# A conditioned attention and MLP block: order and row size of the first loads

### Which function is being tuned?

```python
def adaln(x, c):
    sc = silu(c)
    shift = sc @ shift_w.T + shift_b
    scale = clip(sc @ scale_w.T + scale_b + 1.0, 0.1, 10.0)
    norm = maximum(norm2(x, axis=-1, keepdims=True) * 256 ** -0.5, 1e-6)
    return x / norm * norm_w * scale[:, None, :] + shift[:, None, :]

x = x + attention(adaln(x, c), mask)   # 16 heads of 16, qkv and output projection, masked softmax
x = x + mlp(adaln(x, c))               # w1 to 2 * 1024, silu(x1) * x2, w2 back to 256
```

### What does the change do?

x is laid out on the host so that each partition's four tiles are one row of 4 KB in memory. The first group's x is loaded in two halves of two tiles, one on SyncE's queue and one on ScalarE's, each ahead of all else on its queue, and each with a semaphore of its own. The modulation's weights are split too: scale's half goes on ScalarE's queue and shift's half on SyncE's. SyncE then waits until scale's half has landed before it issues any other weights. On TensorE there are nine warming products in place of ten, and each half of the modulation waits for its own weights. On ScalarE the first split of weights moves behind the shift. On VectorE the mask steps, the clamp and the first two normalised tiles come ahead of the steps on scale.

```diff
@@ names and semaphores
-    x_v = x.rearrange("(g t p) c -> g p t c", g=GROUPS, t=TILES)
+        shift_w_loaded = sem("shift_w_loaded")
-        x_first_loaded, x_loaded, x_squared, x_powed = sem("x_first_loaded"), sem("x_loaded"), ...
+        x_first_loaded = [sem("x_first_loaded_0"), sem("x_first_loaded_1")]
@@ def wait_x(eng, g):
-                eng.wait_ge(x_first_loaded, 16)
+                eng.wait_ge(x_first_loaded[0], 16)
+                eng.wait_ge(x_first_loaded[1], 16)
@@ block.sync
-                    sp.dma_start(x1[:], x_v[0]).then_inc(x_first_loaded, 16)
+                    sp.dma_start(x1[:, 0:2], x[0][:, 0:2]).then_inc(x_first_loaded[0], 16)
...
-                sp.dma_start(x_in[:], x_v[g]).then_inc(x_loaded, 16)
+                sp.dma_start(x_in[:], x[g]).then_inc(x_loaded, 16)
...
             load_x(0)
+            sp.dma_start(mask_raw[row_tile(0), :], mask).then_inc(mask_first_loaded, 16)
             sp.dma_start(vec[:], vecs).then_inc(vec_loaded, 16)
-            sp.dma_start(mask_raw[row_tile(0), :], mask).then_inc(mask_first_loaded, 16)
+            sp.dma_start(mod_sb[:, 1], mod_w[:, 1]).then_inc(shift_w_loaded, 16)
+            sp.wait_ge(mod_loaded, 16)
             load_w(0)
             load_w(1)
             load_x(1)
@@ block.tensor, modulation
                 pe.wait_ge(cond_silu, 1)
-                pe.wait_ge(mod_loaded, 16)
                 for s in range(2):
+                    pe.wait_ge((mod_loaded, shift_w_loaded)[s], 16)
...
-            keep_warm(10)
+            keep_warm(9)
             modulation()
@@ block.scalar
+            act.dma_start(x1[:, 2:4], x[0][:, 2:4]).then_inc(x_first_loaded[1], 16)
             act.dma_start(cond[:], cond_t).then_inc(cond_loaded, 16)
-            act.dma_start(mod_sb, mod_w).then_inc(mod_loaded, 16)
+            act.dma_start(mod_sb[:, 0], mod_w[:, 0]).then_inc(mod_loaded, 16)
@@ x_squares
-                wait_x(act, g)
                 if not is0(g):
+                    wait_x(act, g)
...
                 for t in tiles:
+                    if is0(g):
+                        act.wait_ge(x_first_loaded[t // 2], 16)
@@ order on ScalarE
             x_squares(0)
-            qk_split_hi(0)
             x_norms(0, (2, 3))
             modulation_shift()
+            qk_split_hi(0)
             qk_split_hi(1)
             w_split_hi(1)
@@ order on VectorE
             cond_silu_()
+            masks()
+            x_clamp(0)
+            x_norms_first()
             dve.wait_ge(vec_loaded, 16)
             dve.tensor_scalar(scale_b1[:], vec[:, SCALE_B:SCALE_B + CK], 1.0, None, ALU.add).then_inc(mod_step, 1)
-            masks()
             modulation_scale()
-            x_clamp(0)
-            x_norms_first()
             modulation_norm()
@@ host
-        "x": np.asarray(x).reshape(BATCH * SEQ, C),
+        "x": np.asarray(x).reshape(GROUPS, TILES, P, C).transpose(0, 2, 1, 3),
```

More of the change, by code:

```diff
@@ L169, in block_kernel @@
         cond_silu, mod_done, heads_ready = sem("cond_silu"), sem("mod_done"), sem("heads_ready")
+        shift_w_loaded = sem("shift_w_loaded")
         zeroed = sem("zeroed")
         half_b1_ready, cond_tanh_done = sem("half_b1_ready"), sem("cond_tanh_done")
-        x_first_loaded, x_loaded, x_squared, x_powed = sem("x_first_loaded"), sem("x_loaded"), sem("x_squared"), sem("x_powed")
+        x_first_loaded = [sem("x_first_loaded_0"), sem("x_first_loaded_1")]
+        x_loaded, x_squared, x_powed = sem("x_loaded"), sem("x_squared"), sem("x_powed")
         x_inverted, x_normed, x_biased = sem("x_inverted"), sem("x_normed"), sem("x_biased")
```

### What did one profiled run look like?

The page is one execution under the profiler, slowest core; times in us unless marked ns, Lnnn a source line. Parts: engine busy times, 40 slices in busy tenths (PEclk is TensorE's granted clock), DMA queues, the critical chain, the costliest instruction groups (busy, mean ns, idle before and its releaser), DMA issues.

```text
span 262.8 us, 7071 instructions
## 1 busy us (share of the span) xinstructions
PE 256.2 (97%) x2980; PEld 217.3 (83%) x2980; DVE 186.6 (71%) x295; ACT 155.0 (59%) x314; POOL 98.4 (37%) x95
## 2 busy tenths in 40 slices
PE   7999899999999999999999999999999999999996
PEld 7979787887787879897878889897878889988895
DVE  5765877499889867546989786546988776266653
ACT  5637584658679673654588774654586753155440
POOL 1384376607565534124077415024065521130000
PEclk9979999999999999999999999999999999999999
DMA  6953200000200000003000001000000000100002
GB/s 224 364 146 120 84 4 5 2 2 0 82 2 1 2 0 17 28 22 100 2 2 0 2 0 39 4 22 21 4 2 0 2 0 22 60 0 2 0 0 80
DMA packets 6798, 9.69 MB, mean 37 GB/s; under 512 B 1008, under 2 KB 5360, under 8 KB 6768
## 3 DMA queue, kind: packets, MB, share of 16 engines
q1 hardware_dynamic: 6480, 8.70, 10.1%
q10 hardware_dynamic: 288, 0.56, 0.6%
HBM read 7.15 MB, written 2.10 MB: 35 GB/s over the span
## 4 chain that ended last, share of the span: by engine, by line
PE 90%; DVE 4%; ACT 3%; issue 1%; POOL 1%; DVEq 0%; POOLq 0%; ACTq 0%
PE ps_m L316 31%; PE ps_m L619 13%; PE ps_a L316 10%; PE ps_c L316 5%; PE ps_c L566 4%; PE ps_a L529 4%; PE ps_a L511 3%; PE ps_c L543 3%; PE ps_a L619 2%; PE ps_c L619 2%; PE ps_c L324 2%; PE ps_c L552 2%; PE ps_a L431 1%; PE ps_a L373 1%; PE ps_c L491 1%
## 5 line engine op out<-in xcount | busy, mean ns | idle before, releaser
L316 PE MATMUL ps_m<-h_hi,w_hi 128*128 128x512 f32 x116 | 49.7, 428 | 0.0
L316 PE MATMUL ps_m<-h_lo,w_hi 128*128 128x512 f32 x116 | 45.6, 393 | 0.0
L316 PE MATMUL ps_m<-h_hi,w_lo 128*128 128x512 f32 x116 | 45.5, 392 | 0.0
L930 ACT ACTIVATE g_hi<-gate 128x512 fp32r<-128x512 f32 x32 | 20.3, 636 | 36.5 <-DVE gate L1425 36.5
L1058 POOL TENSOR_TENSOR s_sb<-s_sb,s_max 128x1024 f32<-128x1024 f32 x12 | 23.5, 1955 | 28.8 <-DVE s_max L1376 28.8
L1417 DVE SCALAR_TENSOR_TENSOR gate<-ps_m,vec,gate 128x512 f32<-128x512 f32 x28 | 20.9, 747 | 13.0 <-PE ps_m L316 11.7
L1080 POOL TENSOR_TENSOR g_lo<-gate,g_hi 128x512 fp32r<-128x512 f32 x11 | 14.2, 1295 | 39.8 <-ACT g_hi L930 39.8
L619 PE MATMUL ps_m<-w_hi,g_hi 128*128 128x256 f32 x96 | 27.8, 289 | 0.0
L619 PE MATMUL ps_m<-w_lo,g_hi 128*128 128x256 f32 x96 | 27.0, 281 | 0.0
L619 PE MATMUL ps_m<-w_hi,g_lo 128*128 128x256 f32 x96 | 27.0, 281 | 0.0
L316 PEld LDWEIGHTS ps_m<-h_hi,w_hi 128*128 128x128 f32 x116 | 21.8, 188 | 5.7 <-issue 0.6
(11 more groups left out here) (188 smaller groups left out, 622.9 us busy)
## 6 DMA issues: line engine op xcount, KB each, us to landing
out<-y SPq DMA_DIRECT2D x16, 128.0 KB, 1.7
x_in<-x SPq DMA_DIRECT2D x3, 512.0 KB, 3.9
gate<-weights SPq DMA_DIRECT2D x2, 512.0 KB, 6.0
y<-weights SPq DMA_DIRECT2D x2, 512.0 KB, 5.2
w_raw<-weights SPq DMA_DIRECT2D x2, 512.0 KB, 3.8
w_raw<-weights SPq DMA_DIRECT2D x3, 256.0 KB, 5.5
x<-x SPq DMA_DIRECT2D x1, 512.0 KB, 4.1
s_sb<-mod_w ACTq DMA_DIRECT2D x1, 512.0 KB, 4.9
```

The costliest lines, as they stand in the source:

```text
L316: last = pe.matmul(dst, lhs[a][:, k, lhs_at], rhs[b][:, k, rhs_at], start=(k == 0 and (a, b) == PARTS[0]), stop=(k == n - 1 and (a, b) == ...
L930: act.activation(g_hi[:, j, :], gate[:, j % 2, :], ACT.Copy).then_inc(g_hi_done, 1)
```

### What were the times without the change?

| what | value |
| --- | --- |
| time, median of 3 runs | 264.02 us (263.16 to 264.75) |
| profiled execution, its own time | 264.57 us |
| profiled execution, span | 262.8 us |
| mean granted TensorE clock | 0.994 |
| TensorE matmul busy | 256.2 us, 97% of the span |
| VectorE busy | 186.6 us, 71% |
| ScalarE busy | 155.0 us, 59% |
| GpSimd busy | 98.4 us, 37% |
| TensorE's share of the chain that ended last | 90% |
| x, first group: issue to landing | 512 KB, 4.1 us |
| modulation's weights: issue to landing | 512 KB, 4.9 us |

### What happened to the run time?

Change in run time: +1.0%.

| kernel | time, median | ratio to the kernel before | ratio of the means of all executions |
| --- | --- | --- | --- |
| before | 263.04 us (262.77 to 268.94, 8 runs) | 1 | 1 |
| change | 265.96 us (265.60 to 266.99, 8 runs) | 1.0101, 95% interval 1.0077 to 1.0126 | 1.0080 |
| change, measured once more | 265.97 us (6 runs) beside 263.93 (24 runs) | 1.0112, 1.0064 to 1.0160 | 1.0049 |

The change makes the kernel slower, by 1% on that ratio and by 0.5 to 0.8% over all executions. The ratio leaves out executions over 1.5% above the fastest of the same kernel, and since the fastest of the change is itself slower, a span of 265.2 us is left out for the kernel before and counted for the change; with the limit of the kernel before for both, the two ratios are 1.0097 and 1.0078.

What follows compares the result with a forecast made beforehand. The prediction took the serial start-up to delay TensorE, which bounds the kernel behind it, so transposes 0.6 us earlier carry to the end: 264.0 - 0.6 = 263.4 us, with 261.6 to 264.6 in 8 of 10 cases.

Steps and rivals of the forecast that it cites:

- the front: First 14 us: squares of x begin near 4.4 in place of 4.85, transposes near 8.1, 0.6 us earlier.
- the K projection near 13.3: TensorE's K projection, at 13.87 before, begins near 13.3 because the transposes begin 0.6 us earlier.
- the first splits had more slack than that: Loads and first splits of weights: the held weights lose some 2 us, which the splits' slack more than covers.
- strongest way to slower: ScalarE splits late V weights before h, holding the K projection; idle TensorE stays longer at low clock: 265.6 us; slower overall 0.10.
- one warming product less is 0.46 us: TensorE's start: dropping one of ten warming products saves 0.46 us, with scale's weights there by 5.7.
- The clock: At the K projection it likeliest falls again to 0.50, losing about 1.6 us; kept at full speed, 261.8 us, a quarter.

### Why was the prediction wrong?

The forecast was 263.4 us, 0.6 us under the 264.0 of the three runs that were known; measured were 265.96 us, beside 263.04 for the kernel before: 1% slower. The main cause is two parts of the change together. The hold (no other weights are issued until scale's have landed) made TensorE's K projection begin 0.78 us later than before (14.65 for 13.87). And with one warming product less, on top of it, the executions lost to the clock as well: none of 14 had a span under 263.7 us. An estimate from the profiled executions splits the difference. Where the clock was full at the K projection, the span was 247.4 to 247.7 us more than the K projection's begin. For the kernel before that gives 261.3 to 261.6 us, and its median execution had about 261.2 (263.04 us of time, which is 1.8 us more than the span). For the change it gives 262.1 to 262.4, and its median execution had about 264.2. So 0.8 us of the 2.9 is the later K projection, and about 2 us is the clock.

That these parts matter is shown by the best spans. With the hold alone taken out of the change the best was 261.1 us in place of 263.7, with h split ahead of V's weights 261.3, with ten warming products again 261.9. On the ratio each of these gave about half back (1.0055, 1.0048 and 1.0051 in place of 1.0101), with intervals that overlap that of the change; and with the hold out and ten products it was 1.0044, hardly better. So how much of the 1% is due to which part isn't shown. Neither part made the kernel measurably slower when it was put into the kernel before alone (hold 0.9997; nine products 1.0017, with an interval of 0.9979 to 1.0055).

**Right: the front.** The squares of x were to begin near 4.4 and the transposes of x near 8.1. They began at 4.71 and 8.22, where they had begun at 4.85 and 8.71. The condition's tanh, which ScalarE does first, was itself delayed from 3.43 to 4.54, because the condition is loaded behind half of x.

**Wrong: "the K projection near 13.3".** Even with the hold taken out it began at 13.65, so that 0.4 us at the transposes (8.31 for 8.71) had become 0.2. The step that lost it is the addition of the shift on VectorE: it began 0.47 us earlier, at 10.58 for 11.05, but its first half took 0.95 us in the chain in place of 0.69. GpSimd's split of K's weights ran from 9.69 to 10.96 beside it, where in the kernel before it had ended at 10.57, ahead of that addition. The Trainium skill, "SBUF — State Buffer", section "SBUF: two separate sides", says that a VectorE operation with two SBUF inputs and a GpSimd operation that reads SBUF exclude each other for a whole instruction. The traces agree: in the six of eleven in which that split was still running when the addition began, both halves of the addition took 1.47 to 1.58 us, and the more the longer the overlap (0.32 to 0.44 us); in the five in which it had ended, 1.28 us each time. No run took the split away, but no trace speaks against it.

**Wrong, and the step that failed: "the first splits had more slack than that".** The forecast let the held weights lose some 2 us and put the cost of that at nothing. V's weights lost about 3.1 us: they landed at 12.00, for near 8.9 before (issued at 3.19, some 5.7 us to landing). The hold ended at 6.18 in place of the assumed 5.7, V's weights were issued at 7.04, 3.85 us later than before, and regained only 0.7 us on the way. An estimate of the slack: the first half of h was ready near 11.6, and a split of V's weights holds ScalarE for half a microsecond, so they could have landed near 11.1, 2.2 us later than before. So 2 us would just have passed; of the 3.1 about 1 was left, in which ScalarE stood with h ready behind it. So the K projection began at 14.65 in place of 13.3, and at 13.65 with the hold taken out. In best spans the hold is worth 0.7 us (261.9 against 261.2, the change with ten warming products, with and without it) to 0.9 us (261.7 against 260.8, the kernel before with the hold alone and without). The forecast had this path as its strongest way to slower, and put 265.6 us on it; it had the mechanism and nearly the time, and gave it too little chance. That the time fits is in part luck: it let the clock stay low longer by one late K projection, and the executions of the change lose to the clock in several ways.

**Wrong: "one warming product less is 0.46 us".** It was booked as a gain, on the assumption that scale's weights, half the bytes, would be there by 5.7. They weren't: the load was now third on its queue in place of second and so issued 0.45 us later (1.65 for 1.20), and it took 4.5 to 4.8 us in place of 4.9. It landed at 6.18 and 6.45 in the two traces of the change, so the product's time became idle time, and more: 0.57 and 0.89 us. What idle time can do to the clock was left out of the sum. In the second trace the clock was low from 9 to 19 us, and the K projection began at 16.45. With nine products in the kernel before and nothing else changed, a quarter of the executions had spans of 263.6 to 263.8 us, which none of 79 of the kernel before had.

**The clock: half right.** The forecast was that it would fall again at the K projection at the same cost of 1.6 us. In one trace it did: the first 24 matmuls of the K projection took 7.32 us, against 5.72 at full clock. But that the time would only move by what the chain moves assumed that both kernels lose the same to the clock in every execution; in none of 14 executions was the span of the change under 263.7 us, though 261.9 was possible with its late K projection. The Trainium skill, "TensorE: Matmul & The Clock Gate", section "What's actually happening", says that the clock is set by how busy TensorE has been recently. The traces agree in part: every low stretch that began at about 8 to 9 us came after TensorE had waited ahead of the modulation. But the length of the wait doesn't say what follows: after 0.34 us the clock was low from 9.1 to 19.4 us, after 1.19 us only from 7.8 to 11.2, and after 0.80 us it never fell.

**What stays open.** Why one execution of the same kernel loses nothing to the clock and the next one several us isn't settled, nor why the change as a whole never had an execution without such a loss. The tenth product doesn't work by closing the gap in every execution: with it TensorE still waited 1.01 and 1.15 us in two profiled ones, since the products ran faster there and the weights came later. It is shown by the shares alone. What is left with no hold and ten products, 1.0044 (1.0012 to 1.0076), is open too: the modulation's weights landed at 6.71 in its trace, behind x, which fits, but no run put x back behind them. The rows of 4 KB and the new order on VectorE were in every run of the change and were never taken back.

### What carries over to other kernels?

Products that only keep TensorE busy are not overhead to be trimmed to a forecast landing time: with one taken out of the kernel before, a quarter of the executions had spans 2.7 us above the best, where none of 79 had been, against the 0.46 us that it was to save. Read the landing from traces of the changed queue, for a transfer that moves back one place is also issued later. Before holding transfers back, list what every in-order engine does between the held data and the critical operation; a split that nobody needs yet, standing ahead of one that all wait for, turns late data into a late kernel. Where executions of one kernel fall into groups, compare best spans and the shares of the groups as well as medians: one profile of each kernel showed 1.0 us of a 2.9 us difference.

### What did the runs show of the hardware?

- The same kernel runs at several spans, and they depend on the clock: the kernel before had 260.8 to 261.4 us at a mean clock of 1.0, 261.8 to 263.0 at 0.993 or 0.994, 265.1 to 265.5 at 0.98, and twice 266.8 to 266.9 at 0.974.
- A recorded clock of 1.0 doesn't mean full speed from the start. The kernel before also had 14 executions of 266.9 to 267.2 us at a recorded 1.0 (or 0.999), and the first warming products run at half speed under it: 4.63 us for 20 passes of the identity, 0.23 us each, against 0.14 later (0.86 us for 6). The record seems to begin only when the clock first changes; that is argued from these rows.
- With the other weights held back, scale's half of the modulation's weights (256 KB, behind half of x and the condition) took 4.53 us from issue to landing; before, beside all the weights, the whole (512 KB, behind the condition alone) took 4.9 us. Half the bytes and less traffic gained little.
- The hold brought what it was to protect only some 0.4 us: scale's weights landed at 5.93, 6.04, 6.18, 6.45 and 6.55 with it (mean 6.23), and at 6.39, 6.71 and 6.90 without (mean 6.67). The two ranges overlap.
- An addition on VectorE with both inputs in SBUF (two of 128x512) took 1.28 us with GpSimd idle and 1.47 to 1.58 us when a subtraction on GpSimd was still running at its start; the scaling just ahead of it, with one input in PSUM, took 1.29 us with GpSimd running or not.
